# Squares on alternating row halves, their products on GpSimd, two normalisations on ScalarE

### Which function is being tuned?

```python
def proj_heads(W, bb):
    z = x + x @ W.T + bb
    return z.reshape(b, n, h, d).transpose(0, 2, 1, 3)
q, k1, k2, v1, v2 = (proj_heads(W, bb) for each of five weights)
S1 = jnp.einsum('bhnd,bhne->bhde', k1, v1) / n
S2 = jnp.einsum('bhnd,bhne->bhde', k2, v2) / n
v1m = v1.mean(axis=2, keepdims=True)
v2m = v2.mean(axis=2, keepdims=True)
S12 = S1 * S2
y1 = q @ S1 * v2m
y2 = S12.sum(axis=2, keepdims=True)
y3 = q @ S2 * v1m
y4 = q @ S12
out = y1 * gr(g1) + y2 * gr(g2) + y3 * gr(g3) + y4 * gr(g4)
out = layer_norm(out) * ln_g + ln_b
return out @ Wo.T + bo
```

### Which lines change?

The squares of both batches are one stage of TensorE: matmuls on rows 0 to 63 alternate with those on rows 64 to 127, into a bank for each half (`ps_sq[b]`, `ps_vm[b]`), and `sq` exists twice. The mixing product alternates in the same way between the output halves of `ps_o`. To make room in PSUM, the four projections share one bank, logits and places move into the bank of the transposes, the transposed output into the unused half of `ps_o`. The product S1 * S2 goes from VectorE to GpSimd. The normalisations `xn` and `on`, each in front of a transpose, become a scale and a bias on ScalarE; VectorE makes the small biases `shift` (once) and `nb` (each tile). The orders of the stages on TensorE, VectorE and ScalarE change.

```diff
+        shift = sb("shift", [P, ROWS // P])
+        nb = sb("nb", [P, 1])
...
-        sq = sb("sq", [P, 2, DK * P])
+        sq = two("sq", [P, 2, DK * P])
...
-        ps_kv = [pb("ps_kv0"), pb("ps_kv1")]
+        ps_kv = pb("ps_kv")
         ps_qw = pb("ps_qw")
-        ps_sq = pb("ps_sq")
-        ps_vm = pb("ps_vm")
+        ps_sq = [pb("ps_sq0"), pb("ps_sq1")]
+        ps_vm = [pb("ps_vm0"), pb("ps_vm1")]
         ps_o = pb("ps_o")
-        ps_d = pb("ps_d")
+        ps_d = ps_x
+        norm_bank = ps_vm[1]
...
-            for t in range(NTILE):
+
+            def both_squares(t, b):
+                need(pool, "sm", t, per=2, i=b)
+                need(pool, "o", t, back=1)
+                pool.tensor_tensor(mx[:, b, 2, :], sq[b][:, 0, :], sq[b][:, 1, :], ALU.mult).then_inc(s["s12"], 1)
+
+            def keep(t):
                 pool.wait_ge(s["xf"], t + 1)
                 pool.tensor_copy(routing.xf[:, t, 0:D], xf[:, :]).then_inc(routing.kept, 1)
-                if t >= 2:
-                    routing.scatter(pool, t - 2)
+
+            for n in range(2, NTILE + 3):
+                if n < NTILE + 2:
+                    for b in range(2):
+                        both_squares(n - 2, b)
+                if n >= 3:
+                    keep(n - 3)
+                if n >= 5:
+                    routing.scatter(pool, n - 5)
...
+            def norm(t, p):
+                need(act, "xt", t, back=1)
+                act.wait_ge(s["shift"], 1 if isinstance(t, int) and t < PAIRS - 1 else 2)
+                act.activation(xn[:, :], row(t), ACT.Identity, scale=rstd[:, bass.ds(t, 1)],
+                               bias=shift[:, bass.ds(t, 1)]).then_inc(s["xn"], 1)
+
+            def mixed(t, p):
+                need(act, "nb", t)
+                need(act, "ot", t, back=1)
+                act.activation(on[:, :], ps_o[:, 0:D], ACT.Identity, scale=inv[:, :], bias=nb[:, :])\
+                   .then_inc(s["on"], 1)
...
-            ticks(act, [(4, routed), (1, transposed), (3, norm_mixed), (1, projected(0)), (3, turned),
+                    norms.act_d(act, PAIRS - 1, norm_bank)
+
+            ticks(act, [(4, routed), (1, transposed), (3, norm_mixed), (3, mixed), (3, turned), (1, projected(0)), (0, norm),
                         (4, split_pieces(act, experts_weights.gate_up_high)), (0, last_norm), (1, queries((0,))),
                         (3, norm_out), (1, projected(1)), (1, queries((1, 2)))], last_norm_end)
...
-                need(dve, "ot", t, back=1)
-                dve.tensor_scalar(on[:, :], ps_o[:, 0:D], mv[:, 0:1], inv[:, :], ALU.subtract, ALU.mult)\
-                   .then_inc(s["on"], 1)
+                need(dve, "on", t, back=1)
+                dve.scalar_tensor_tensor(nb[:, :], mv[:, 0:1], -1.0, inv[:, :], ALU.mult, ALU.mult)\
+                   .then_inc(s["nb"], 1)
 
             def squares(b):
                 def f(t, p):
                     need(dve, "sq", t, per=2, i=b)
                     need(dve, "o", t, back=1)
-                    dve.tensor_tensor(sq[:, :, :].rearrange("p w (c d) -> p (w c) d", d=P),
-                                      ps_sq[:, :].rearrange("p (w d) -> p w d", d=P),
+                    need(dve, "av", t, back=1, per=2, i=b)
+                    need(dve, "s12", t, back=1, per=2, i=b)
+                    dve.tensor_tensor(sq[b][:, :, :].rearrange("p w (c d) -> p (w c) d", d=P),
+                                      ps_sq[b][:, :].rearrange("p (w d) -> p w d", d=P),
                                       wide(mask[:, :].rearrange("p (o d) -> p o d", o=1), [P, 4, P]), ALU.mult)\
                        .then_inc(s["sm"], 1)
                     need(dve, "sm", t, per=2, i=b)
-                    dve.tensor_tensor(mx[:, b, 2, :], sq[:, 0, :], sq[:, 1, :], ALU.mult).then_inc(s["s12"], 1)
-                    dve.tensor_tensor(mx[:, b, 0:2, :], ps_vm[:, :].rearrange("p (w d) -> p w d", w=2), sq[:, :, :],
+                    dve.tensor_tensor(mx[:, b, 0:2, :], ps_vm[b][:, :].rearrange("p (w d) -> p w d", w=2), sq[b][:, :, :],
                                       ALU.mult).then_inc(s["av"], 1)
                 return f
...
-            def norm(t, p):
-                need(dve, "xt", t, back=1)
-                dve.tensor_scalar(xn[:, :], row(t), mean[:, bass.ds(t, 1)], rstd[:, bass.ds(t, 1)], ALU.subtract,
-                                  ALU.mult).then_inc(s["xn"], 1)
+                low(ot_lo[:, :, :], ps_o[:, D:].rearrange("p (k r) -> p k r", k=DK), ot_hi[:, :, :], "ot_l")
+
+            def shift_of(at):
+                dve.scalar_tensor_tensor(shift[:, at], mean[:, at], -1.0, rstd[:, at], ALU.mult, ALU.mult)\
+                   .then_inc(s["shift"], 1)
...
-            ticks(dve, [(3, stats_mixed), (4, routed), (1, transposed), (3, norm_mixed), (2, squares(0)),
-                        (1, projected(0)), (4, logit), (5, address), (3, turned),
-                        (4, rank_sub), (4, split_pieces(dve, experts_weights.gate_up_low)), (2, squares(1)),
-                        (4, rank_beats), (0, norm), (0, last_norm), (4, rank_count), (3, norm_out),
-                        (4, rank_mask), (1, projected(1)), (4, rank_total), (4, rank_slots)], lambda t, p: None)
+                        shift_of(slice(last, last + 1))
+
+            norms.need(dve, "mu", PAIRS - 2)
+            norms.need(dve, "rs", PAIRS - 2)
+            shift_of(slice(0, PAIRS - 1))
+            ticks(dve, [(3, stats_mixed), (5, rank_beats), (4, routed), (5, rank_count), (1, transposed),
+                        (5, rank_mask), (3, norm_mixed), (5, rank_total), (5, rank_slots), (2, squares(0)),
+                        (3, turned), (1, projected(0)), (4, split_pieces(dve, experts_weights.gate_up_low)),
+                        (2, squares(1)), (0, last_norm), (3, norm_out), (4, logit), (5, address),
+                        (4, rank_sub), (1, projected(1))], lambda t, p: None)
...
-            def squares(b):
-                def f(t, p):
-                    need(pe, "kv_l", t, per=2)
-                    if b:
-                        need(pe, "av", t, per=2, i=0)
-                    else:
-                        need(pe, "av", t, back=1, per=2)
-                    r = slice(b * S, (b + 1) * S)
-                    for j in range(2):
-                        for ct in range(DK):
-                            c = slice(ct * P, (ct + 1) * P)
-                            o = (2 * j + ct) * P
-                            for i, (x, y) in enumerate(hi_lo_products(kv_hi[p], kv_lo[p], kv_hi[p], kv_lo[p])):
-                                mm = pe.matmul(ps_sq[:, o:o + P], x[r, 2 - 2 * j, c], y[r, 3 - 2 * j, c],
-                                               start=i == 0, stop=i == 2)
-                    for i, x in enumerate((kv_hi[p], kv_lo[p])):
-                        mm = pe.matmul(ps_vm[:, :], mean_of[r, :],
+            def squares(t, p):
+                need(pe, "kv_l", t, per=2)
+                need(pe, "av", t, back=1, per=2)
+                if isinstance(t, int) and t < 2:
+                    norms.need(pe, ("sd1", "sd2")[t], PAIRS - 1)
+                halves_of = [slice(b * S, (b + 1) * S) for b in range(2)]
+                for j in range(2):
+                    for ct in range(DK):
+                        c = slice(ct * P, (ct + 1) * P)
+                        o = (2 * j + ct) * P
+                        for i, (x, y) in enumerate(hi_lo_products(kv_hi[p], kv_lo[p], kv_hi[p], kv_lo[p])):
+                            for b, r in enumerate(halves_of):
+                                pe.matmul(ps_sq[b][:, o:o + P], x[r, 2 - 2 * j, c], y[r, 3 - 2 * j, c],
+                                          start=i == 0, stop=i == 2)
+                for i, x in enumerate((kv_hi[p], kv_lo[p])):
+                    for b, r in enumerate(halves_of):
+                        mm = pe.matmul(ps_vm[b][:, :], mean_of[r, :],
                                        x[r, :, :].rearrange("r (w o) d -> r w o d", o=2)[:, :, 1, :],
                                        start=i == 0, stop=i == 1)
-                    mm.then_inc(s["sq"], 1)
-                return f
+                        if i:
+                            mm.then_inc(s["sq"], 1)
...
                 def f(t, p):
                     need(pe, "xa_l", t)
-                    need(pe, "kv_l", t, back=1, per=2, i=i)
+                    if i:
+                        need(pe, "kv_l", t, per=2, i=0)
+                    else:
+                        need(pe, "kv_l", t, back=1, per=2)
                     at = slice(2 * i * D, 2 * (i + 1) * D)
-                    product(ps_kv[i][:, :], xa, columns(at), bias_row[:, at]).then_inc(s[f"kv{i}"], 1)
+                    product(ps_kv[:, :], xa, columns(at), bias_row[:, at]).then_inc(s[f"kv{i}"], 1)
...
-                need(pe, "lgc", t, back=2)
-                turn(ps_d[:, 0:D], on, "ot")
+                turn(ps_o[:, D:], on, "ot")
...
```

(63 more changed lines are left out.)

### What did one profiled run look like?

How to read it: one execution, slowest core, us unless ns; L and a number is a source line. 1 busy time by engine, 2 the same in 40 slices (tenths; PEclk the granted TensorE clock), 3 DMA queues, 4 the chain that set the end, 5 groups by cost and what they waited for, 6 DMA issues and landing times. The chain is left out here.

```text
span 1383.9 us, 25005 instructions
## 1 busy us (share of the span) xinstructions
PE 1319.0 (95%) x8037; PEld 1175.1 (85%) x8037; DVE 965.7 (70%) x1660; ACT 833.3 (60%) x1428; POOL 388.5 (28%) x407
## 2 busy tenths in 40 slices
PE   7999999999999999997999999948999999999995
PEld 7889999999999999986888888836888888888884
DVE  2467777777777777766655666655778888888872
ACT  2368777778787877774322233213666776666662
POOL 2000000000000000001012233242366666666775
PEclk9999999999999999999977789857999999999997
DMA  4688889998999986551000001024555555564540
GB/s 156 198 271 239 247 242 249 248 252 239 246 243 247 249 244 194 171 145 47 1 16 31 30 34 42 31 77 126 157 143 147 146 146 138 134 144 126 146 104 1
DMA packets 105727, 209.20 MB, mean 151 GB/s; under 512 B 20681, under 2 KB 47057, under 8 KB 105682
## 3 DMA queue, kind: packets, MB, share of 16 engines
q1 hardware_dynamic: 79650, 166.78, 39.3%
q0 software_dynamic: 26032, 41.87, 15.3%
HBM read 164.98 MB, written 47.38 MB: 153 GB/s over the span
## 5 line engine op out<-in xcount | busy, mean ns | idle before, releaser
L495 DVE TENSOR_TENSOR n_lo<-n_raw,n_hi 112x1024 fp32r<-112x1024 f32 x128 | 156.2, 1221 | 15.7 <-ACT n_hi L370 15.5
L1686 POOL DMA_INDIRECT out<-e_y,e_token x92 | 155.5, 1690 | 35.6 <-issue 30.9
L1402 POOL DMA_DIRECT2D r_xs<-a_bias_row x47 | 28.7, 611 | 471.2 <-PE ps_s L600 471.2
L633 PE MATMUL ps_m<-v_hi,w_hi 128*128 128x256 f32 x512 | 150.6, 294 | 4.7 <-DVE w_lo L500 4.7
L500 DVE TENSOR_TENSOR w_lo<-ps_v,w_hi 128x512 fp32r<-128x512 f32 x128 | 87.7, 685 | 88.8 <-ACT w_hi L382 88.7
L1755 ACT ACTIVATE stage<-e_ps_u,e_gub 128x512 f32<-128x512 f32 x92 | 63.3, 688 | 137.3 <-PE e_ps_u L1919 121.5
L633 PE MATMUL ps_m<-v_lo,w_hi 128*128 128x256 f32 x512 | 145.1, 283 | 0.0
L633 PE MATMUL ps_m<-v_hi,w_lo 128*128 128x256 f32 x512 | 145.1, 283 | 0.0
L600 PE MATMUL ps_s<-halves,g_hi 128*128 128x404 f32 x512 | 141.5, 357 | 0.2 <-DVE halves L490 0.2
L370 ACT ACTIVATE n_hi<-n_raw 112x1024 fp32r<-112x1024 f32 x128 | 135.0, 1055 | 1.9 <-DMA n_raw<-ctxN 1.9
L490 DVE TENSOR_TENSOR halves<-stage,halves 128x1616 fp32r<-128x1616 f32 x64 | 117.8, 1841 | 15.6 <-ACT halves L363 15.6
(11 more groups left out here) (262 smaller groups left out, 3639.7 us busy)
## 6 DMA issues: line engine op xcount, KB each, us to landing
stage<-ctxT SPq DMA_DIRECT2D x64, 808.0 KB, 6.7
n_raw<-ctxN SPq DMA_DIRECT2D x64, 448.0 KB, 5.9
n_raw<-ctxN SPq DMA_DIRECT2D x64, 384.0 KB, 7.1
r_xs<-a_bias_row POOLq DMA_DIRECT2D x47, 514.0 KB, 4.6
e_gu_raw<-gu SPq DMA_DIRECT2D x46, 512.0 KB, 3.9
e_x_raw<-r_xs SPq DMA_DIRECT2D x23, 514.0 KB, 4.6
e_dn_raw<-dn SPq DMA_DIRECT2D x23, 512.0 KB, 3.3
rows<-ws_w SPq DMA_DIRECT2D x4, 1024.0 KB, 6.5
```

Source lines behind the costliest of these rows:

```text
L495: dve.tensor_tensor(n_lo[b][:, :, :], n_raw[c % 2][:, :, b, :], n_hi[b][:, :, :].bitcast(F32), ALU.subtract).then_inc(n_lo_done, 1)
L633: mm = pe.matmul(ps_m[:, 0:D], x[:, h, k, :, :], y[:, ft, :], start=c == 0 and h == 0 and k == 0 and i == 0, stop=c == CH - 1 and h == 1 a ...
L1686: pool.indirect_dma_start(flat, bass.IndirectOffsetOnAxis(ap=token[u % 4][:, j:j + 1], axis=0), y[u % 2][:, j, :], None, bounds_check=ROWS ...
```

### How fast was the old version?

| | before |
|---|---|
| time, median of 3 (lowest to highest) | 1384.54 us (1380.7 to 1384.89) |
| profiled execution: time, span | 1385.61 us, 1383.9 us |
| mean granted TensorE clock | 0.947 |
| PE busy (matmuls) | 1319.0 us, 95% |
| PEld busy (weight loads) | 1175.1 us, 85% |
| DVE busy | 965.7 us, 70% |
| ACT busy | 833.3 us, 60% |
| POOL busy | 388.5 us, 28% |

### What was predicted before the run?

TensorE was taken to bound the latent attention. Saving 2.4 us by overlap less 0.4 us of waiting gives 2.0 us a tile, 32 us over 16 tiles: 1384.5 - 32 = 1352.5; predicted 1352 us, range 1326 to 1380.

### Faster or slower?

The edit saved 4.8% of the run time.

| | before | after |
|---|---|---|
| time, median (lowest to highest) | 1384.72 us (1380.7 to 1388.62) | 1318.34 us (1317.2 to 1318.53) |
| ratio, 95% interval | | 0.9519 (0.9491 to 0.9547) |
| profiled span | 1383.9 us | 1315.5 us |
| mean granted TensorE clock | 0.947 | 0.976 |
| PE, DVE, ACT, POOL busy | 1319.0, 965.7, 833.3, 388.5 us | 1234.7, 941.0, 849.8, 413.2 us |

The kernel is 66 us faster; 1352 was forecast, with 1326 as the lower bound. All of it lies in the latent attention and the step to the experts. From the first start of a square to the first gate matmul of the experts it went from 290.2 us (655.7 to 945.9 us) to 219.6 us (658.0 to 877.6 us), 70.6 us less; it starts 2.3 us later, and from there to the end of the span the kernels take 438.0 and 437.9 us.

A forecast was written before the change was run, and what follows sets the result against it.

The forecast's parts named there:

- overlap of the halves: Squares and mixing product in latent attention: full side-by-side running of opposite array halves would save 3.2 us a tile; 2.4 expected.
- a new wait: In front of the transposed output: normalisation gains a VectorE operation and ScalarE hop, behind shorter squares; 0.4 us a tile.
- matmuls on opposite halves run side by side only in part, since their weight loads may queue: Squares and mixing product on TensorE: every matmul keeps its own weight load, so 2.4 of 3.2 us a tile is saved.
- 2.4 us saved, 0.4 us of new waiting, net 2.0 us a tile: TensorE's tile in latent attention: partial overlap saves 2.4 us, waiting before the transposed output costs 0.4, net 2.0.
- Net 2.0 us a tile, by 16 tiles 32 us: Whole latent attention: the net saving a tile times 16 tiles, taking 1384.5 us to 1352.5 us.
- A clock that stays up: Fast end of the range: full overlap of the halves together with a TensorE clock that stays up, 1326 us.
- the strongest way to slower: Weight loads queue, nothing overlaps, new waits cost 0.8 us a tile and keep the clock low: 1397.5 us; slower 0.10.
- What VectorE loses is worth nothing in itself: Latent attention: TensorE is busy 30.00 of 30 us, VectorE only 18 to 20, so work taken off VectorE gains nothing.
- GpSimd beside its scatter: GpSimd's scatter takes 4 x 0.98 us and issue gaps, about 5 us of a tick; the moved products fit beside it.

### Why was the prediction wrong?

The direction and the two mechanisms it named (overlap of the halves, a new wait) were right; the forecast gain of 32 us was half of the measured 66 us, because the sum had no term for the clock.

- **Main cause of the measured 66 us.** Two effects of about equal size, both of TensorE's list. The list became shorter: the mean tile takes 11.41 us, where a tile took 13.80 at the full clock, 36 us over the stage. And the granted clock, 0.77 to 0.84 in eleven of the fifteen 15-us stretches from 670 to 895 us before, is 1.00 in the whole stage after, which gives back the 15.71 - 13.80 = 1.91 us that the mean tile had lost, 29 us (34.5 us when counted from the granted clock). With the matmuls of the two halves no longer alternating, in the squares and in the mixing product (both pairings undone), the changed kernel took 1347.7 us; with TensorE's list also back in the old order it took 1380.8 us, 1.006 times the kernel before (1.0003 to 1.0118). Between these two, the tile at the full clock grew from 12.80 (764.49 - 751.69) to 13.83 us, 15 us over the stage, and most of the other 18 us is the clock.
- **That matmuls on opposite halves run side by side only in part, since their weight loads may queue: too careful.** The squares run fully side by side, weight loads included: a pair with its two loads starts every 0.11 us, as one did before. They went from 4.0 to 2.07 us a tile. The mixing product overlaps in part, from 2.46 to 1.53 us, where full overlap would give 1.23. The Trainium skill, "TensorEngine Tiling", section Key Properties, says that different tiles can execute weight loads and matmuls in parallel; the 0.11 us of the squares agrees.
- **2.4 us saved, 0.4 us of new waiting, net 2.0 us a tile: nearly right.** The matmuls save 1.93 + 0.93 = 2.86 us, and the new wait for the normalisation on ScalarE is 0.65 us. Another 0.16 us, which the sum did not have, come off at the transposed output: the next start follows it after 0.19 us, where it was 0.35 us with squares behind it. The net of one tile is 13.80 - 11.43 = 2.37 us.
- **The step that failed: "Net 2.0 us a tile, by 16 tiles 32 us".** It priced the saving at the full clock, multiplied, and put the clock at nothing. The forecast had noted that a tile takes some 15.4 us instead of 13.8 where the clock is 0.79, and then left that lost time in both kernels without giving a reason. A clock that stays up stood only in the range, together with full overlap, for 58 us in all. What came is 36 us of shorter list (32 were forecast) plus 29 us of clock (none was).
- **That the new waits keep the clock low (the strongest way to slower): wrong.** With the waits the clock is 1.00, so they did not lower it. Nor are they needed to hold it up: with both pairings undone TensorE is busy for 15.00 of 15 us from 715 to 835 us and the clock is 1.00. The Trainium skill, "TensorE: Matmul & The Clock Gate", section HAM oscillation, warns of idle gaps of TensorE; here the clock fell in a list without any gap, so that rule does not explain this case. The short waits of the changed kernel, 0.65 us, with which the clock stayed up, say nothing against it.
- **What did move the clock: where the logits and the squares stand in TensorE's list.** Two kernels with the same matmuls, without pairing and with the squares apart, differ only in the place of the logits and places: some 0.8 us of matmuls of 8 columns, either between the first projections and the second squares, or behind the queries. Early they gave 1380.8 us, with the clock at 0.73 to 0.95 in ten of the eleven 15-us stretches from 730 to 895 us (and at 0.99 to 1.00 in the four before); late 1359.8 us, with 1.00 in all of them up to 865 us, near the end of the stage. With the logits early but the squares standing together, the kernel took 1345.4 us, and the clock stayed at 0.89 or above from 715 to 865 us. So either place alone is nearly enough. In the kernel before, the low clock comes soon after logits and second squares: a product of 128x128 that starts every 0.11 us at the full clock starts every 0.21 us from 791.75 on.

```profile
787.36 0.17 PE L1210 MATMUL a_ps_d<-a_wr_hi,a_xr_hi 128*128 128x8 f32 x1
...
788.50 0.32 PE L1249 MATMUL a_ps_sq<-a_kv_hi 64*128 64x128 f32 x1
...
791.65 0.31 PE L1210 MATMUL a_ps_qw<-a_xa_hi,halves 128*128 128x128 f32 x1
791.75 0.41 PE L1210 MATMUL a_ps_qw<-a_xa_lo,halves 128*128 128x128 f32 x1
791.97 0.63 PE L1210 MATMUL a_ps_qw<-a_xa_hi,halves 128*128 128x128 f32 x2
```

  That this stretch of short matmuls is what the clock falls after is not shown. The same stretch stands in the next tile, where it is not followed by a fall: the same product starts every 0.11 us, and the clock is 1.00 from 805 to 820 us.

```profile
804.32 0.17 PE L1210 MATMUL a_ps_d<-a_wr_hi,a_xr_hi 128*128 128x8 f32 x1
...
805.46 0.33 PE L1249 MATMUL a_ps_sq<-a_kv_hi 64*128 64x128 f32 x1
...
808.45 0.27 PE L1210 MATMUL a_ps_qw<-a_xa_lo,halves 128*128 128x128 f32 x1
808.56 0.39 PE L1210 MATMUL a_ps_qw<-a_xa_hi,halves 128*128 128x128 f32 x2
```

- **"What VectorE loses is worth nothing in itself": off by some.** With the product and both normalisations back on VectorE the kernel took 1328.0 us, 9.7 us more: with TensorE's tile at 11.4 us, VectorE's list reaches into its path, by 0.5 us a tile in front of the output product. Some 3.5 us of the 9.7 are a lower clock, 0.80 and 0.97 from 685 to 715 us.
- **GpSimd beside its scatter: right.** A product takes 741 ns there, and TensorE waited for none in the middle of the stage.
- **Open.** Why the late logits are enough, or the squares standing together, was found by trial, not derived; how the chip weighs the work was not measured. Nor is it shown why, in one and the same list, the clock falls in some ticks and not in others. The pairing may have a share in the clock: with both pairings undone the clock is still below 1.00 at both ends of the stage, 6.6 us in all, and with the pairing of the squares alone undone 5 us are lost from 700 to 745 us. A kernel that keeps the pairings and has the logits early was not run, nor one that keeps the pairing of the mixing product in the old order.

### What carries over to other kernels?

Read the granted clock of the stage before pricing a change in TensorE's list: where it is below 1.00 and TensorE is never idle, the lost time is a term of its own, and a mere reordering can give it back (21 us here for moving 0.8 us of logit matmuls, in a kernel with the squares apart). Matmuls that use half of the array's rows or columns should stand next to their other half, into another bank or other output rows. Once TensorE's tile is shorter, the lists of the other engines come into its path, and moving work between them pays: about 10 us here. That it pays only then was not tested.

### What did the runs show of the hardware?

- Matmuls of 64 rows on opposite row halves, with their weight loads, run fully side by side: a pair every 0.11 us, as a single one before. Those of 128 rows and 64 columns on opposite output halves overlap in part: 24 of them took 1.53 us instead of 2.46.
- Even in serial order the second half's first square started 0.11 us before the last of the first half, and both halves took 3.17 us where they took 2 x 2.0 us with other work between them.
- The granted clock fell to its lower level in a list of matmuls without a gap, and with the squares apart the place of 0.8 us of 8-column matmuls decided it: 0.73 to 0.95 in ten of eleven stretches, or 1.00. In one and the same list it fell in some ticks and not in others.
- A 128x256 fp32 product of two operands takes 741 ns on GpSimd and 425 ns on VectorE; scaling a 128x256 tile out of PSUM takes 564 ns on ScalarE and 544 ns on VectorE.
